# One load for the feed-forward weights, and ScalarE's two loads issued behind a wait for x

## The chip, the cores and the metric

The kernel runs on all eight cores of one Trainium2 chip, in one launch. Each core works on one of the eight batch entries (256 rows of 256 features, fp32) and holds its own copy of every weight; no core talks to another. The metric is the device time in microseconds, which is that of the slowest core.

## The reference

A block of three parts, each with a residual connection and a layer norm in front. The first and the third are the same feed-forward part (`f` and `b` in the kernel) with the same weights, the second is attention with low-rank queries and keys (`q`).

```
x = x + 0.5 * ffn(layernorm(x))
x = x + attention(layernorm(x))
x = x + 0.5 * ffn(layernorm(x))

ffn(x):  logits = sigmoid(x @ router_W.T), each repeated twice, + biases      (64 columns from 32)
         the 8 largest of each row are kept, scaled to a sum of 8             (gating)
         out = x @ base_W.T + 2 * ((x @ A.T) * gating) @ B.T

attention(x):  q_a = x @ w_qa.T (192);  q = rmsnorm(q_a) @ w_qb.T   (16 heads of 128 + 64)
               ckv = x @ w_kva.T (64 + 64); keys and values from rmsnorm of the first 64
               rotary on the 64-wide parts, causal softmax, out @ w_o.T
```

## The kernel before

The 256 rows are two tiles of 128 rows (t = 0 and 1), one row to a partition. Every engine runs a list of stages written out by hand (`ORDER`, lines 63 to 111): a word such as `gate_f.1.4` is stage, row tile, step. An engine works through its list in order and waits on semaphores inside the stages, so a wait holds up all that stands behind it on that engine.

Loads are issued by two engines. SyncE issues fifteen before its first store, in this order (lines 294 to 308): x, the identity (the front of `consts`), the feed-forward weights `fw` in two transfers, `qkv_wt`, the first four heads of `qb_nope`, `wk_raw`, two pieces of `rotary_raw`, the rest of `consts`, the rest of `qb_nope` in two, and so on to `wo_t`. `fw` has 2 x 352 columns in each partition: 96 for router and A (`0:RA`) and 256 for base_W (`RA:FW`), twice, because the 256 input features are two blocks of 128. The first transfer takes the 96 columns of both blocks (`route_w_loaded`), the second the 256 (`base_w_loaded`); so each moves two separate pieces in each partition. ScalarE issues two loads right after it has warmed up its table (lines 477 to 480): `gains`, which holds the biases of the router and the gains of the two rms norms, and `lora_t`, which holds B.

Who uses them at the start of the kernel:

- VectorE (list on line 91): the statistics of x (`norm_f`, line 551 waits for x), x minus its mean (`shift_f`, line 525), then `gains.0.0` (lines 530 to 534, which wait for `gains` and the identity and write `gdiag`), then the gate of both row tiles (`gate_f`, lines 557 to 591, step by step; step 2 adds the biases), then `center.0.0` (line 541, which takes the mean out of `qkv_wt`), then `add_f` (line 597, the residual, x1).
- TensorE (line 65): `fill` (matmuls on constants), the transposes of the shifted x (`turn_x_f`, line 766), `route_f` for both tiles (line 794, router and A), `gains.0.0` (line 771, needs `gdiag`), `base_f.0.0` (line 805), `center.0.0` (line 785, waits for `qkv_wt` and for the copy of the gains' bank), then `turn_h_f`, `base_f.1.0` and `lora_f` (line 815, with `lora_t`); after them `absorb` (line 866), `turn_x_q`, `qkv` (line 838) and `center.0.1` (line 785 again, on `fw`).
- ScalarE (line 80): the copies of the transposes (`turn_x_f`, line 400), the exponentials of the gate (line 387), the copy of the gains' bank (line 381), `turn_h_f`; then `turn_x_q.0.0`, `rotary_w.0.0` (line 429, waits for the first piece of `rotary_raw`), `turn_x_q.1.0`.
- GpSimd: the reciprocal roots of the norms; it issues no loads.

The rest of the kernel (queries, keys, scores, softmax, values, projection, second feed-forward) follows from `center.0.1` on and is not touched.

Of the kernel before, what the change touches and what calls it, by code (L numbers as in the profile page):

```python
# [19 lines left out]
RA = NR + R  # L20
FW = RA + H
# [100 lines left out]
def build(nc, x, consts_in, gains_in, ffn_w, lora_b, qkv_w, wk, qb_nope_in, rotary_in, wv, wo_t_in, out):  # L122
    ctx = ExitStack()
    with ctx:
        def sb(name, shape, dt=F32):
            return ctx.enter_context(nc.sbuf_tensor(name, shape, dt))

        def sem(name):
            return ctx.enter_context(nc.semaphore(name))
# [8 lines left out]
        fw = sb("fw", [P, KH, FW])  # L138
# [93 lines left out]

        x_loaded, gains_loaded = sem("x_loaded"), sem("gains_loaded")
        ident_loaded, tables_loaded = sem("ident_loaded"), sem("tables_loaded")
        route_w_loaded, base_w_loaded, lora_loaded, qkv_w_loaded = sem("route_w_loaded"), sem("base_w_loaded"), sem("lora_loaded"), sem("qkv_w_loaded")
        wk_loaded = sem("wk_loaded")

        qb_nope_loaded = [sem(f"qb_nope_loaded{n}") for n in range(len(LOADS))]
# [25 lines left out]
        def tile_cols(t):  # L264
            return slice(t * P, (t + 1) * P)
# [23 lines left out]
        @block.sync  # L289
        def _(sp):  # L290
            def load(dst, src, s):
                sp.dma_start(dst, src).then_inc(s, 16)  # L292

            load(x_sb[:], x, x_loaded)
            load(consts[:, 0:C_MASK], consts_in[:, 0:C_MASK], ident_loaded)
            load(fw[:, :, 0:RA], ffn_w[:, :, 0:RA], route_w_loaded)
            load(fw[:, :, RA:FW], ffn_w[:, :, RA:FW], base_w_loaded)
            load(qkv_wt[:], qkv_w, qkv_w_loaded)
            load(qb_nope[:, 0:4], qb_nope_in[:, 0:4], qb_nope_loaded[0])
            load(wk_raw[:], wk, wk_loaded)  # L300
            load(rotary_raw[:, :, 0:4], rotary_in[:, :, 0:4], rotary_loaded[0])
            load(rotary_raw[:, :, 4:8], rotary_in[:, :, 4:8], rotary_loaded[1])
            load(consts[:, C_MASK:C_ALL], consts_in[:, C_MASK:C_ALL], tables_loaded)
            load(qb_nope[:, 4:8], qb_nope_in[:, 4:8], qb_nope_loaded[1])
            load(qb_nope[:, 8:16], qb_nope_in[:, 8:16], qb_nope_loaded[2])
            load(rotary_raw[:, :, 8:16], rotary_in[:, :, 8:16], rotary_loaded[2])
            load(wv_raw[:], wv, wv_loaded)
            load(wo_t[:], wo_t_in, wo_loaded)
            for t in range(NT):
                sp.wait_ge(out_ready, t + 1)  # L310
                sp.dma_start(out[:, t, :], out_sb[:, t, :]).then_inc(stored, 16)
            sp.wait_ge(stored, 16 * NT)
# [65 lines left out]
        def _(act):  # L378
# [84 lines left out]
            def turn_p(t, g):  # L463
                n, _, _ = group(t, g)
                act.wait_ge(probT_psum, n + 1)
                if n >= BUF:
                    act.wait_ge(o_ready, n - BUF + 1)
                nc.scalar.copy(probT[:, n % BUF, :], probT_ps[:]).then_inc(probT_ready, 1)  # L468
# [7 lines left out]

            act.wait_ge(pool_consts, 3)
            nc.scalar.activation(table_warm[:], nhalf[:], ACT.Exp)
            act.dma_start(gains[:], gains_in).then_inc(gains_loaded, 16)
            act.dma_start(lora_t[0:R, :], lora_b).then_inc(lora_loaded, 16)  # L480
            for stage, t, i in stages("scalar"):
# [280 lines left out]
        def _(pe):  # L762
# [10 lines left out]
            def center(i):  # L773

                if i == 0:
                    pe.wait_ge(qkv_w_loaded, 16)
                    pe.wait_ge(gqs_ready, 1)
                else:
                    pe.wait_ge(base_w_loaded, 16)
                    pe.wait_ge(route_w_loaded, 16)  # L780
                    pe.wait_ge(centered, 1)
                w = fw if i else qkv_wt
                cols = w.shape[2]
                for k in range(KH):
                    last = mm(score_ps[0][:, 0:cols], warm_src[:], w[:, k, :], start=(k == 0), stop=(k == KH - 1))  # L785
                last.then_inc(center_psum, 1)

            def route(name, t):
                pe.wait_ge(route_w_loaded, 16)
                if name == "b":  # L790
                    pe.wait_ge(centered, 2)
                pe.wait_ge(ln[name]["xT_ready"], t + 1)
                for k in range(KH):
                    last = mm(side_ps[name][t][:, ROUTE_AT:ROUTE_AT + RA], ln[name]["xT"][:, k, tile_cols(t)], ffn_weights[name][:, k, 0:RA],
                              start=(k == 0), stop=(k == KH - 1))
                last.then_inc(ffn[name]["route_ready"], 1)

            def base(name, t):

                pe.wait_ge(base_w_loaded, 16)  # L800
                if name == "b":
                    pe.wait_ge(centered, 2)
                pe.wait_ge(ln[name]["xT_ready"], t + 1)
                for k in range(KH):
                    mm(sum_ps[name][t][:, 0:H], ln[name]["xT"][:, k, tile_cols(t)], ffn_weights[name][:, k, RA:FW], start=(k == 0), stop=False)  # L805
# [128 lines left out]
            def turn_p(t, g):  # L934
                n, _, _ = group(t, g)
                pe.wait_ge(prob_ready, n + 1)
                if n:
                    pe.wait_ge(probT_ready, n)
                else:

                    pe.wait_ge(kc_ready, NT)
                for j in range(BANK // P):
                    last = turn(probT_ps[:, j * P:(j + 1) * P], prob[:, n % BUF, j * P:(j + 1) * P])
                last.then_inc(probT_psum, 1)
# [47 lines left out]
            for stage, t, i in stages("tensor"):  # L992
                if stage == "gains":
                    query_gains()
                if stage == "center":
                    center(i)
# [4 lines left out]
                if stage in ("route_f", "route_b"):  # L1001
                    route(stage[-1], t)
                if stage in ("base_f", "base_b"):
                    base(stage[-1], t)
# [93 lines left out]
```

## Time and profile before

| | |
|---|---|
| median of three runs | 80.15 us (80.1 to 82.39) |
| the profiled execution | 79.93 us |
| its span, slowest core | 78.1 us (cores 0 and 7) |
| spans of all cores 0 to 7 | 78.1, 76.9, 77.8, 77.9, 77.6, 76.1, 77.6, 78.1 us |
| busy share of the span | TensorE 91%, VectorE 67%, ScalarE 60%, GpSimd 34% |
| chain that ended last, by engine | TensorE 72%, DMA 9%, VectorE 5%, issue 4%, ScalarE 3%, SyncE's queue 3% |
| granted TensorE clock, core 7 | full in all 40 slices |

The span is counted from the first to the last instruction of a core; some 1.8 us of the profiled execution lie around it. The chain that ended last is followed back from the last instruction, at each step to what released it. A DMA in that chain runs from the start of its issue to its landing, so it holds the time in the queue as well as the transfer. Instants below are microseconds from the start of the span.

### The profile page before, as it was taken

The numbers are of one execution on the slowest core, as the hardware profiler recorded it, in microseconds if no ns is written. First come the engines' busy times: TensorE is split into PE (matmuls) and PEld (weight loads), VectorE is DVE, ScalarE is ACT, GpSimd is POOL, SyncE is SP. The second block draws the span as 40 slices with busy tenths as digits, with TensorE's granted clock in tenths as the row PEclk, the third lists the DMA queues.
The fourth block names the chain that finished last, engine by engine and source line by source line (L and its number), as shares of the span: only waits on it lengthen the run. The fifth ranks groups of instructions, "written<-read, shape, count | busy, mean of one in ns | idle before, by whom it ended". The sixth has DMA issues, their size and how long they took to land.

```text
span 78.1 us, 1858 instructions; the slowest of 8 cores (76.1 to 78.1 us)
## 1 busy us (share of the span) xinstructions
PE 71.5 (91%) x610; PEld 59.1 (76%) x610; DVE 52.1 (67%) x228; ACT 47.0 (60%) x140; POOL 26.4 (34%) x52
## 2 busy tenths in 40 slices
PE   4999899999999899899999999999999999978930
PEld 4987665867778787659898779799988997948610
DVE  0091896658999066372858999999969669653830
ACT  6103411565657755885999999995988685512010
POOL 5045000599767977517330305300005200004000
PEclk9999999999999999999999999999999999999999
DMA  1779987999999820000000000000000000000011
GB/s 22 208 138 278 280 193 134 301 312 334 274 342 375 369 117 17 0 4 0 0 4 0 8 0 0 0 4 8 0 0 0 0 0 0 8 0 0 0 67 67
DMA packets 3321, 7.56 MB, mean 97 GB/s; under 512 B 560, under 2 KB 1904, under 8 KB 3184
## 3 DMA queue, kind: packets, MB, share of 16 engines
q1 hardware_dynamic: 3088, 7.31, 31.2%
q10 hardware_dynamic: 224, 0.13, 0.7%
q8 instruction: 5, 0.08, 0.4%
q14 instruction: 4, 0.03, 0.1%
HBM read 7.18 MB, written 0.26 MB: 95 GB/s over the span
## 4 chain that ended last, share of the span: by engine, by line
PE 72%; DMA 9%; DVE 5%; issue 4%; ACT 3%; SPq 3%; ACTq 0%
PE bank L766 15%; PE bank L930 11%; PE bank L900 9%; DMA qkv_wt<-in_qkv_w 9%; PE bank L961 7%; PE bank L866 6%; PE bank L881 5%; PE bank L976 4%; PE bank L805 3%; PE bank L785 3%; PE bank L815 3%; PE bank L838 3%; SPq L292 3%; PE bank L979 2%; ACT qb_nope L459 1%
## 5 line engine op out<-in xcount | busy, mean ns | idle before, releaser
L459 ACT ACTIVATE qb_nope<-qb_nope,low 128x128 f32<-128x128 f32 (+1 forms) x32 | 14.3, 449 | 0.3 <-DVE low L682 0.2
L682 DVE CUSTOM_DVE_ANT_0 qb_nope<-bank,consts 128x128 f32<-128x128 f32 (+1 forms) x32 | 9.8, 354 | 3.5 <-issue 3.5
L364 POOL TENSOR_TENSOR qnat<-qr 128x256 f32<-128x256 f32 x8 | 5.9, 733 | 9.3 <-DVE qr L671 9.3
L468 ACT COPY probT<-bank 128x512 f32<-128x512 f32 x12 | 7.1, 593 | 2.3 <-PE bank L766 2.1
L697 DVE TENSOR_TENSOR qb_nope<-qb_nope,inv 128x512 f32<-128x512 f32 x12 | 8.0, 684 | 0.1
L360 POOL TENSOR_TENSOR qr<-qnat,consts 128x256 f32<-128x256 f32 x8 | 6.4, 806 | 4.7 <-ACT qnat L442 4.7
L766 PE MATMUL bank<-consts,qb_nope 128*128 128x128 f32 x48 | 7.4, 277 | 0.2 <-DVE qb_nope L697 0.2
L442 ACT ACTIVATE qnat<-bank,rms 128x512 f32<-128x512 f32 x8 | 5.5, 686 | 3.0 <-PE bank L900 3.0
L331 POOL TENSOR_SCALAR b_var<-b_mv 128x1 f32<-128x1 f32 x2 | 0.8, 424 | 18.6 <-DVE b_mv L555 18.6
L900 PE MATMUL bank<-wq_hi,qlT 128*128 128x512 f32 x16 | 6.9, 433 | 0.0
L961 PE MATMUL bank<-probT,kc 128*64 128x128 f32 x96 | 6.3, 277 | 0.0
L900 PE MATMUL bank<-wq_lo,qlT 128*128 128x512 f32 x16 | 6.3, 395 | 0.0
L766 PEld LDWEIGHTS bank<-consts,qb_nope 128*128 128x128 f32 x48 | 5.3, 140 | 1.2 <-issue 0.7
L459 ACT ACTIVATION_READ_ACCUMULATOR qb_nope<-qb_nope,low 128x1 f32 x32 | 6.1, 191 | 0.0
L961 PEld LDWEIGHTS bank<-probT,kc 128*64 128x64 f32 x96 | 5.3, 137 | 0.9 <-issue 0.5
L984 PE MATMUL bank<-warm_src 128*128 128x128 f32 x20 | 4.8, 429 | 1.1 <-POOL rms_eps L319 1.1
L866 PEld LDWEIGHTS bank<-wk_raw,qb_nope 128*64 128x64 f32 x128 | 4.3, 137 | 1.7 <-issue 1.7
L866 PE MATMUL bank<-wk_raw,qb_nope 128*64 128x64 f32 x128 | 5.2, 227 | 0.2 <-issue 0.2
L984 PEld LDWEIGHTS bank<-warm_src 128*128 128x128 f32 x20 | 4.5, 331 | 1.0 <-POOL rms_eps L319 1.0
L766 PE MATMUL bank<-consts,qnat 128*128 128x128 f32 x32 | 4.9, 277 | 0.3 <-DVE qT_lo L645 0.3
L353 POOL TENSOR_TENSOR wq_lo<-rotary_raw,wq_hi 128x512 fp32r<-128x512 f32 x4 | 5.0, 1272 | 0.4 <-ACT wq_hi L429 0.4
L930 PE MATMUL bank<-keyT_hi,qT_hi 128*128 128x256 f32 x16 | 5.0, 312 | 0.0
(150 smaller groups left out, 179.8 us busy)
## 6 DMA issues: line engine op xcount, KB each, us to landing
wo_t<-in_wo_t SPq DMA_DIRECT2D x1, 2048.0 KB, 18.1
qb_nope<-in_qb_nope SPq DMA_DIRECT2D x2, 384.0 KB, 9.5
qb_nope<-in_qb_nope SPq DMA_DIRECT2D x1, 768.0 KB, 11.8
wk_raw<-in_wk SPq DMA_DIRECT2D x1, 512.0 KB, 9.2
rotary_raw<-in_rotary SPq DMA_DIRECT2D x2, 256.0 KB, 9.8
rotary_raw<-in_rotary SPq DMA_DIRECT2D x1, 512.0 KB, 13.0
wv_raw<-in_wv SPq DMA_DIRECT2D x1, 512.0 KB, 13.8
qkv_wt<-in_qkv_w SPq DMA_DIRECT2D x1, 320.0 KB, 7.0
```

The source lines that it names most:

```text
L360: nc.gpsimd.tensor_tensor(qr1[:, n % 2], qnat[:, n % QBUF, :, KL:KD], cos_t[:, t, :].unsqueeze(1).broadcast_to([P, HG, DR]), ALU.mult).the ...
L364: nc.gpsimd.tensor_tensor(qnat[:, n % QBUF, :, KL:KD], qr1[:, n % 2], qr2[:, n % 2], ALU.add).then_inc(rot_ready, 1)
L459: last = nc.scalar.activation(prob[:, n % BUF, part], neg[:, n % BUF, part], ACT.Exp, scale=-1.0, bias=low[:, t, h:h + 1], accum_out=den[: ...
L468: nc.scalar.copy(probT[:, n % BUF, :], probT_ps[:]).then_inc(probT_ready, 1)
L682: last = nc.vector.tensor_tensor_reduce(neg[:, n % BUF, part], score_ps[n % 2][:, part], mask[:, S - width:S], 1.0, BIG, ALU.add, ALU.min, ...
L697: nc.vector.tensor_tensor(by_head, by_head, inv[:, t, heads].unsqueeze(2).broadcast_to([P, GROUP[t], width]), ALU.mult).then_inc(prob_read ...
L766: return nc.tensor.transpose(dst, src, ident)
L866: last = mm(bank[two * QT:(two + 1) * QT, at:at + KL], qb_nope[:, h, rows], wk_raw[:, h, :], start=True, stop=True)
L900: last = mm(chunk_ps[:], q, w[:, part, heads, :].rearrange("p h c -> p (h c)"), start=(k == 0), stop=(k == len(parts) - 1))
L930: last = mm(score_ps[n % 2][:, j * width:(j + 1) * width], q[:, h, :], key[:, 0:width], start=(k == 0), stop=(k == len(parts) - 1))
L961: last = mm(o_ps[t][part][two * KL:(two + 1) * KL, pair * P:(pair + 1) * P], kc[:, k, 0:KL], probT[:, n % BUF, j * width + k * P:j * width ...
L984: mm(score_ps[1][:, 0:P], warm_src[:], warm_src[:], start=True, stop=True)
```

## The change

The feed-forward weights come in one transfer, in the place of the two, with one semaphore for all who waited for either. ScalarE waits for x before it issues its two loads. The lists of stages are the same.

```diff
-            load(fw[:, :, 0:RA], ffn_w[:, :, 0:RA], route_w_loaded)
-            load(fw[:, :, RA:FW], ffn_w[:, :, RA:FW], base_w_loaded)
+            load(fw[:], ffn_w, ffn_w_loaded)
...
             nc.scalar.activation(table_warm[:], nhalf[:], ACT.Exp)
+            act.wait_ge(x_loaded, 16)
             act.dma_start(gains[:], gains_in).then_inc(gains_loaded, 16)
             act.dma_start(lora_t[0:R, :], lora_b).then_inc(lora_loaded, 16)
...
                 else:
-                    pe.wait_ge(base_w_loaded, 16)
-                    pe.wait_ge(route_w_loaded, 16)
+                    pe.wait_ge(ffn_w_loaded, 16)
                     pe.wait_ge(centered, 1)
...
             def route(name, t):
-                pe.wait_ge(route_w_loaded, 16)
+                pe.wait_ge(ffn_w_loaded, 16)
...
             def base(name, t):
-                pe.wait_ge(base_w_loaded, 16)
+                pe.wait_ge(ffn_w_loaded, 16)
```

## Rows read from the trace of the kernel before

**Rows 1.** Spans and mean granted clock of the cores: three of eight.

```profile
core 0: 78.1 us, clock 1.000
core 1: 76.9 us, clock 0.995
...
core 7: 78.1 us, clock 1.000
```

**Rows 2.** Chain in order of time, core 7: start us, us, what.

```profile
2.93 6.98 DMA qkv_wt<-in_qkv_w
...
17.86 1.19 PE bank L785 x4
```

**Rows 3.** Chain in order of time, core 0.

```profile
4.56 10.81 DMA rotary_raw<-in_rotary
...
17.96 1.19 PE bank L785 x4
```

**Rows 4.** Timeline, ScalarE, core 0: start us, us, what, [idle before <-releaser].

```profile
15.39 0.62 ACT L429 CAST wq_hi<-rotary_raw 128x512 fp32r<-128x512 f32 x1 [1.45 <-DMA rotary_raw<-in_rotary]
```

**Rows 5.** Timeline, TensorE, core 1: route and lora.

```profile
6.98 1.13 PE L794 MATMUL bank<-fw,f_xT 128*128 128x96 f32 x8 [0.95 <-DMA fw<-in_ffn_w]
...
11.70 1.29 PE L815 MATMUL bank<-lora_t,f_hT 128*128 128x256 f32 x4
```

**Rows 6.** Timeline, TensorE, core 7: route and lora.

```profile
7.06 1.13 PE L794 MATMUL bank<-fw,f_xT 128*128 128x96 f32 x8 [0.16 <-DMA fw<-in_ffn_w]
...
12.22 1.29 PE L815 MATMUL bank<-lora_t,f_hT 128*128 128x256 f32 x4
```

**Rows 7.** Timeline, VectorE, core 7: x landed, gdiag, gate begins.

```profile
4.02 0.43 DVE L551 BATCH_NORM_STATS2 f_st<-x_sb 128x6 f32<-128x256 f32 x1 [4.02 <-DMA x_sb<-in_x]
...
5.63 0.28 DVE L532 TENSOR_SCALAR gdiag<-consts,gains 128x128 f32<-128x128 f32 x1
5.83 0.28 DVE L533 TENSOR_SCALAR gdiag<-consts,gains 128x128 f32<-128x128 f32 x1
8.10 0.18 DVE L562 TENSOR_SCALAR f_den<-f_ex 128x32 f32<-128x32 f32 x1 [1.99 <-ACT f_ex L387]
```

**Rows 8.** Timeline, ScalarE, core 7: copy of the first transpose.

```profile
6.08 0.37 ACT L400 COPY f_xT<-bank 128x256 f32<-128x256 f32 x1 [3.85 <-PE bank L766]
```

**Rows 9.** Timeline, DMA issues of SyncE (SPq) and ScalarE (ACTq), core 7.

```profile
1.03 0.41 ACTq L479 DMA_DIRECT2D gains<-in_gains  x1
1.48 0.52 ACTq L480 DMA_DIRECT2D lora_t<-in_lora_b  x1
1.63 1.26 SPq L292 DMA_DIRECT2D fw<-in_ffn_w  x2
2.93 0.58 SPq L292 DMA_DIRECT2D qkv_wt<-in_qkv_w  x1
```

**Rows 10.** DMA issues, core 7: KB each, us from issue to landing.

```profile
fw<-in_ffn_w SPq DMA_DIRECT2D x1, 256.0 KB, 5.9
...
fw<-in_ffn_w SPq DMA_DIRECT2D x1, 96.0 KB, 5.4
gains<-in_gains ACTq DMA_DIRECT2D x1, 65.0 KB, 3.3
...
lora_t<-in_lora_b ACTq DMA_DIRECT2D x1, 64.0 KB, 4.4
```

**Rows 11.** DMA issues, core 0.

```profile
gains<-in_gains ACTq DMA_DIRECT2D x1, 65.0 KB, 2.5
```

**Rows 12.** Stretches, core 0: us, busy by engine, clock, DMA share, GB/s.

```profile
3.40:5.20 1.80, 1.80 (x10) 1.80 (x10) 1.72 (x9) 0.00 (x0) 0.83 (x2) 1.00 0.52 92
5.20:9.80 4.60, 4.60 (x25) 3.83 (x23) 2.43 (x18) 1.69 (x5) 1.12 (x4) 1.00 0.99 283
```

**Rows 13.** Stretches, core 7.

```profile
3.40:5.20 1.80, 1.80 (x9) 1.56 (x8) 1.14 (x7) 0.00 (x0) 0.28 (x2) 1.00 0.68 96
5.20:9.80 4.60, 4.03 (x21) 3.10 (x20) 2.51 (x18) 1.69 (x5) 1.68 (x5) 1.00 0.96 277
```

More of the change, by code:

```diff
@@ L234, in build @@
         ident_loaded, tables_loaded = sem("ident_loaded"), sem("tables_loaded")
-        route_w_loaded, base_w_loaded, lora_loaded, qkv_w_loaded = sem("route_w_loaded"), sem("base_w_loaded"), sem("lora_loaded"), sem("qkv_w_loaded")
+        ffn_w_loaded, lora_loaded, qkv_w_loaded = sem("ffn_w_loaded"), sem("lora_loaded"), sem("qkv_w_loaded")
         wk_loaded = sem("wk_loaded")
```

## The prediction

> **What bounds the kernel now.** The view of the cores comes first, because the time is that of the slowest and the spans differ by 2 us [rows 1]. Then the chain of waits of several cores, read only up to `center.0.1` (the second time line 785 appears), where the loads stop mattering: on core 7 it begins at 17.86 and the span ends 60.2 us later, on core 0 at 17.96 and 60.1 us [rows 1 to 3]. The rest of the span is almost the same for both, so what the change can win or lose lies in the first 18 us.
>
> There the cores stand behind different loads. On core 7 the chain goes from the issue of `qkv_wt` at 2.93 to its landing 6.98 us later, at 9.91 [rows 2]. On core 0 it is the first piece of `rotary_raw`, issued at 4.56 and landed at 15.37, and the timeline shows ScalarE idle for 1.45 us because of it [rows 3, 4]. `rotary_w.0.0` stands ahead of `turn_x_q.1.0` in ScalarE's list, so the second row tile waits for rotary weights it does not need.
>
> The third limit is the gate. On core 1, `route_f` starts at 6.98, held 0.95 us by `fw`, and `lora_f` at 11.70, so 4.72 us from one to the other [rows 5]. On core 7 it is 7.06 to 12.22, or 5.16 [rows 6]. I read the extra 0.44 us as the lateness of `qkv_wt` on core 7: `center.0.0` stands in front of `turn_h_f` on TensorE. Inside the 4.72 us VectorE steps through both tiles' gates nearly without a pause. On core 7 they begin at 8.10 [rows 7], 1.04 after `route_f`, so without the `qkv_wt` wait `lora_f` comes 4.72 - 1.04 = 3.68 us after the gate begins.
>
> **The change part by part.**
>
> *One issue fewer.* The two issues of `fw` take 1.26 us together, and `qkv_wt`, which also brings both feature blocks in one transfer, takes 0.58 [rows 9]. One issue of that size replaces two, so `qkv_wt` and all later loads leave SyncE 1.26 - 0.58 = about 0.65 us earlier. Whether they land earlier depends on the transfers ahead of them.
>
> *Fewer pieces.* Row by row 352 KB now come as one piece per partition instead of four (two of 384 bytes, two of 1024). From 3.40 to 5.20, when mostly these and `lora_t` are moving, core 0 carries 92 GB/s and core 7 96, with the DMA engines busy 0.52 and 0.68 of the time; from 5.20 to 9.80, with large pieces, they carry 283 and 277 [rows 12, 13]. The slow stretch moves 92 x 1.8 = 166 KB, which at 283 GB/s takes 0.59 us. At best, then, 1.8 - 0.59 = 1.2 us disappear from the queue ahead of `qkv_wt` and `rotary_raw`; at worst none, if the slow stretch comes from something other than piece size. I take 0.9, since the earlier issue alone is worth 0.65 and the rows show idle DMA engines just then.
>
> *Landing of `fw`.* `route_f` now needs the whole. The small part landed 5.4 us after its issue began, the large one 5.9 [rows 10]. With issues at 1.63 and about 2.26 these are 7.03 and 8.2 on core 7. The merged transfer at 277 GB/s needs 1.3 us where the two took the slow stretch and more, so I put it at 5.5 to 6.5, with 8.2 as the far bound. `route_f` cannot start before the copy of the first transpose, which ends at 6.08 + 0.37 = 6.45 [rows 8]. So `fw` is hidden behind x and its transposes, and `route_f` moves from 7.06 to about 6.47. The gate could then begin at 6.47 + 1.04 = 7.51, or 0.59 earlier.
>
> *The wait for x.* ScalarE stands behind x until 4.02 on core 7 [rows 7]. Then come two issues of 0.41 and 0.52 us [rows 9], ending near 5.0. Its next work, the copy at 6.08, came after 3.85 us of idling [rows 8], so ScalarE itself loses nothing, with 1 us to spare. What is late next is `gains`. It was issued at 1.03 and landed 3.3 later, 2.5 on core 0 [rows 9 to 11]; VectorE used it from 5.63. Issued at 4.06, it lands at 7.36 by that 3.3. `gains.0.0` stands in VectorE's list ahead of every gate step: two instructions, 5.63 to 6.11 or 0.48 us [rows 7], which formerly filled an idle hole of 2 us and now do not. The gate begins at 7.36 + 0.06 + 0.48 = 7.90. That is later than the 7.51 that `fw` would allow, yet 0.20 earlier than 8.10. `gains` becomes the bound of the gate. For its price I have 2.5 and 3.3 (lightly loaded queues), 4.4 (`lora_t`, same queue, beside `fw`) and 5.9 (on SyncE's own queue) [rows 10, 11]. I take 3.3, since the queue and size are the same. `lora_t` follows at about 4.52 + 4.4 = 8.9 and is needed only at `lora_f`, near 11.6: hidden, with 2.7 us to spare. TensorE's own `gains.0.0` and the copy on ScalarE follow `gdiag` and end near 9, before `center.0.0` could matter to `turn_h_f`.
>
> That choice of 3.3 is where queues must be weighed. `lora_t`, on ScalarE's queue, landed at 5.9, ahead of the small part of `fw` at 7.03 which SyncE began 0.15 us after it [rows 9, 10]; so ScalarE's loads do not line up behind SyncE's. The Trainium skill, page "DMA: Bandwidth & Descriptors", section "Queues, rings and completion order", says that each DMA engine takes turns between the queues that have work, so a short queue need not wait out a long one. By that rule 3.3 to 4.4 would hold even with SyncE's backlog; strict order of issue would give what SyncE's loads show.
>
> *x itself* shares the DMA engines with two loads fewer until it lands. I count nothing for that; the bounds are 0 and about 0.3 us.
>
> **Sum.** Core 7: gate 0.20 earlier, and the 0.44 us behind `qkv_wt` gone (it would land near 9.0, about when the copy of the gains' bank is done), so `lora_f` at 7.90 + 3.68 = 11.58 instead of 12.22 and 0.64 us saved, to a span of 77.5. Core 0: `rotary_raw` lands 0.9 earlier, all within its 1.45 us of idling, to 77.2. Core 1 follows its gate and stays below 77. Slowest core: 78.1 - 0.64 = 77.46. Against the profiled execution, 79.93 - 0.64 = 79.3; the median of the runs is 0.2 above that execution, so **79.5 us**, with 78.9 to 80.0 as this case's own range.
>
> **The rivals.**
>
> *Gains late (slower).* The wait at `fw` is replaced by a longer one at `gains`. Core 7 breaks even when `lora_f` stays at 12.22, which puts the gate at 8.54 and the landing of `gains` at 8.0, 3.94 us after issue. With `lora_t`'s 4.4 it lands at 8.46, the gate begins at 9.0, and the time is 80.15 + 0.46 = 80.6; with 5.9 it is 82.1. For it: the backlog is deepest just then, with DMA share 0.96 and 0.99 [rows 12, 13]. Against it: the separate queue. The same page and section say that a semaphore's increment lands only after all earlier writes of its DMA engine, on any queue; by that, `gains` would also pay for SyncE's pieces in flight. No row here separates that.
>
> *Loads no faster.* If the slow stretch is not about pieces, `rotary_raw` lands where it did, core 0 keeps 78.1, and the time stays at 80.15, whatever core 7 gains. For it: `rotary_raw` took 10.81 us, far more than 0.65 of issue could explain [rows 3].
>
> *The whole `fw` late.* The first consumer pays for a transfer it needs only a quarter of. At the far bound of 8.2 the gate begins at 9.24 and `lora_f` at 12.92: 0.7 worse, 80.85. It decides from 7.5 on. Against it: the change takes 0.65 us of issue and two loads out of the queue ahead.
>
> *More than forecast.* x 0.3 earlier, `gains` in 2.5, `rotary_raw` 1.2 earlier: the gate begins near 7.2, `lora_f` at 10.9, core 7 saves 1.3 and core 0 1.2, which gives 78.9. Only with further help in the rest of the span does it reach 78.5.
>
> **How the numbers follow.** Forecast 0.46, gains late 0.18, loads no faster 0.16, `fw` late 0.08, more than forecast 0.12. The range runs from 78.4 (below the best case) to 80.8 (gains late by `lora_t`'s price, `fw` late at its bound), leaving out the expensive end of gains late and the luckiest loads. A difference of 2%, 1.6 us, is about what a measurement of this kernel tells from none. Faster by that means under 78.55: 0.09, from the last rival. Slower means over 81.75: 0.06, from `gains` taking 5.5 us and more. Within 2%: 0.85.
>
> **What would show it.** One issue of `fw` near 0.6 us, `qkv_wt` issued near 2.3; over 200 GB/s from 3.4 to 5.2; `route_f` at 6.5 on core 7, waiting for the transpose and not for a DMA; VectorE waiting for `gains` at line 532, landing near 7.4; `center.0.0` no longer idle for `qkv_wt`; less than 0.7 us of idling of ScalarE at line 429 on core 0. A landing of `gains` after 8.0, or `rotary_raw` still at 15.4, would prove the forecast wrong.

## The result

The changed kernel is slower. Its median is 86.45 us over four executions (86.26 to 87.21) where the kernel before gave 80.3 us: a ratio of 1.079, with a 95% interval of 1.071 to 1.088. The forecast was 79.5 us, and the range 78.4 to 80.8; the time lies 5.65 us above its end. The profiled execution took 86.3 us. Some executions on eight cores come out longer than the rest at a lower clock, whatever the kernel, and every ratio here leaves them out.

First the cores, three of eight [answers to rows 1]: span, and mean granted clock.

```profile
core 0: 83.3 us, clock 0.959
...
core 2: 84.5 us, clock 0.935
...
core 7: 83.8 us, clock 0.951
```

Every core lost 5 to 8 us, and no core has its full clock any more. Some lines of code stand one lower than before (the copies of the transposes at 399, `route_f` at 793, `lora_f` at 814). Then the profile page of the changed kernel (core 2): the slices of TensorE's busy share and of its clock, and the chain by line.

```profile
PE   5983209999999999998999999999999999996950
...
PEclk9999555559999999999999999999999999999998
...
PE bank L766 14%; DMA gains<-in_gains 10%; PE bank L929 10%; PE bank L899 9%; PE bank L960 6%; PE bank L804 6%; PE bank L880 5%; PE bank L865 4%; PE bank L784 4%; PE bank L975 4%; DMA x_sb<-in_x 3%; PE bank L814 3%; PE bank L837 3%; PE bank L978 2%; PE bank L771 1%
```

A hole of TensorE in slices 4 to 6, half the clock in slices 5 to 9, and a new entry in the chain: the load of `gains`, 10% of the span, where no load of `gains` stood before. The chain of waits of core 7 (start, us, what) says how they hang together [answers to rows 2]:

```profile
0.73 2.77 DMA x_sb<-in_x
...
3.52 8.51 DMA gains<-in_gains
...
12.05 0.28 DVE gdiag L532
12.33 0.21 DVE gdiag L533
...
12.59 1.22 PE bank L771 x2
13.81 1.71 PE bank L804 x4
15.51 2.13 PE bank L784 x4
```

x, then the issue of `gains` that waited for it, then 8.51 us of that load, then a string of TensorE work that takes up to twice as long as before. The timeline of the same core has the steps of the forecast [answers to rows 6, 7, 9]:

```profile
1.64 0.42 SPq L292 DMA_DIRECT2D fw<-in_ffn_w  x1
2.10 0.43 SPq L292 DMA_DIRECT2D qkv_wt<-in_qkv_w  x1
...
3.05 0.43 SPq L292 DMA_DIRECT2D wk_raw<-in_wk  x1
...
3.52 0.37 ACTq L479 DMA_DIRECT2D gains<-in_gains  x1
...
7.03 1.13 PE L793 MATMUL bank<-fw,f_xT 128*128 128x96 f32 x8 [1.25 <-DMA fw<-in_ffn_w]
...
12.05 0.28 DVE L532 TENSOR_SCALAR gdiag<-consts,gains 128x128 f32<-128x128 f32 x1 [6.83 <-DMA gains<-in_gains]
...
12.45 0.17 DVE L562 TENSOR_SCALAR f_den<-f_ex 128x32 f32<-128x32 f32 x1
...
18.64 1.29 PE L814 MATMUL bank<-lora_t,f_hT 128*128 128x256 f32 x4
```

The gate begins at 12.45, where it had begun at 8.10 [rows 7], and `lora_f` at 18.64 instead of 12.22 [rows 6]. Over the eight cores the second `center` (`center.0.1`) starts at a median of 24.4 instead of 17.7: 6.6 us lost, and a loss of about the same size, 6.15 us, in the time.

*Why `gains` took 8.5 us.* It lines up. The DMA issues of core 7 with the KB and the us from issue to landing, and the DMA queues, first from 3.5 to 7.5, then from 7.5 to 9.5 (packets, MB, share; q1 is SyncE's queue, q10 ScalarE's):

```profile
wk_raw<-in_wk SPq DMA_DIRECT2D x1, 512.0 KB, 8.7
...
qb_nope<-in_qb_nope SPq DMA_DIRECT2D x1, 384.0 KB, 7.3
fw<-in_ffn_w SPq DMA_DIRECT2D x1, 352.0 KB, 5.4
qkv_wt<-in_qkv_w SPq DMA_DIRECT2D x1, 320.0 KB, 6.4
...
gains<-in_gains ACTq DMA_DIRECT2D x1, 65.0 KB, 8.5
```

```profile
q1 hardware_dynamic: 376, 0.96, 96.6%
...
q1 hardware_dynamic: 154, 0.46, 81.9%
q10 hardware_dynamic: 59, 0.03, 6.8%
```

With the instants of issue, `fw` lands at 7.0, `qkv_wt` at 8.5, the first `qb_nope` (issued 2.58) at 9.9, `wk_raw` at 11.75, `gains` at 12.0: the order of their issue, across both queues. For 4 us after `gains` was issued ScalarE's queue moved not one packet. From then on its packets move beside SyncE's: 59 by 9.5, and all 224 that this queue moves in the whole kernel, those of `lora_t` among them, by 12.0. So what lines up is the start and the landing; in between the packets of the two queues mix.

*What the hole did to the clock.* Stretches of core 7 (us, busy of TensorE, its weight loads, VectorE, ScalarE, GpSimd, granted clock, DMA share, GB/s):

```profile
8.00:10.00 2.00, 0.17 (x2) 0.00 (x0) 0.00 (x0) 0.33 (x2) 0.00 (x0) 1.00 0.99 285
10.00:12.00 2.00, 0.00 (x0) 0.00 (x0) 0.00 (x0) 0.00 (x0) 0.00 (x0) 0.71 1.04 367
12.00:14.00 2.00, 1.42 (x3) 1.18 (x4) 1.88 (x13) 0.16 (x1) 0.00 (x0) 0.50 1.09 399
...
16.00:18.00 2.00, 2.00 (x7) 1.28 (x6) 0.32 (x1) 0.14 (x1) 0.00 (x0) 0.59 0.99 266
```

TensorE has nothing to do between `route_f` and `gdiag`; within that hole the clock falls from its upper level (1.00, 2.4 GHz) to the lower (0.50, 1.2 GHz), and it stays there after work has resumed, until 16 to 18. In TensorE's timeline the matmuls of `gains.0.0`, `base_f` and `center.0.0` now take 1.22, 1.91 and 2.34 us (1.22, 1.71 and 2.13 of the chain). Before, on the same core:

```profile
8.02 0.62 PE L771 MATMUL bank<-gdiag,warm_src 128*128 128x256 f32 x2
8.48 1.03 PE L805 MATMUL bank<-fw,f_xT 128*128 128x256 f32 x4
9.96 1.34 PE L785 MATMUL bank<-qkv_wt,warm_src 128*128 128x320 f32 x4 [0.44 <-DMA qkv_wt<-in_qkv_w]
```

### The profile page after: what moved, and what is told of

The parts are those of the page before. It is cut to its first block, busy times and chain, and to the rows that moved or that the text cites. A ratio compares the mean times of both kernels' runs of the same rounds, so it can differ in the third digit from the quotient of the medians.

```text
span 84.5 us, 1857 instructions; the slowest of 8 cores (83.0 to 84.5 us)
## 1 busy us (share of the span) xinstructions
PE 73.4 (87%) x610; PEld 60.7 (72%) x610; DVE 52.5 (62%) x228; ACT 46.9 (56%) x140; POOL 26.5 (31%) x52
## 4 chain that ended last, share of the span: by engine, by line
PE 70%; DMA 14%; DVE 6%; ACT 4%; issue 3%; ACTq 0%
PE bank L766 14%; DMA gains<-in_gains 10%; PE bank L929 10%; PE bank L899 9%; PE bank L960 6%; PE bank L804 6%; PE bank L880 5%; PE bank L865 4%; PE bank L784 4%; PE bank L975 4%; DMA x_sb<-in_x 3%; PE bank L814 3%; PE bank L837 3%; PE bank L978 2%; PE bank L771 1%
## 6 DMA issues: line engine op xcount, KB each, us to landing
qb_nope<-in_qb_nope SPq DMA_DIRECT2D x1, 768.0 KB, 14.1
```

## The experiments

Theory **order**: loads are served in the order of issue, whichever engine issues them, so a load issued after x waits for all that SyncE has issued by then. Theory **queue**: ScalarE's queue is slow by itself, or the wait costs ScalarE's own work. Theory **clock**: part of the loss is TensorE at half its clock, not the late gate. And the merge may have a price of its own.

### Each part alone

The merge without the wait (from the changed kernel):

```diff
-            act.wait_ge(x_loaded, 16)
             act.dma_start(gains[:], gains_in).then_inc(gains_loaded, 16)
```

> The changed kernel without ScalarE's wait for x: the feed-forward weights still come in one transfer, gains and lora_t are issued at once. If the wait is what costs (gains take their turn behind everything issued earlier, on either queue), gains land near 4.4 as before, the gate begins near 8 and the time is 79.5 to 81. If the merged transfer, which landed 6.1 us after its issue and held route_f on core 2, is a large part of the loss, the gate begins near 9 and the time is 81.5 to 83.

Measured: 82.69 us, 1.024 [1.010, 1.037]. `gains` lands at 3.9 to 4.4 again, but `fw` at 6.9 to 8.1, and `route_f` starts at 7.0 to 8.15 where the first transfer alone had let it start at 6.0 to 7.1. Core 0, which had stood behind `rotary_raw` [rows 3, 4], gained: its span is 76.9 instead of 78.1, and ScalarE no longer waits there. The slowest are cores 4 and 1, at 80.6 and 79.3. `route_f` and a stretch of core 1, then of core 7 (78.0):

```profile
7.74 1.97 PE L792 MATMUL bank<-fw,f_xT 128*128 128x96 f32 x8 [1.44 <-DMA fw<-in_ffn_w]
...
8.00:10.00 2.00, 2.00 (x10) 1.91 (x10) 0.71 (x3) 0.54 (x2) 0.00 (x0) 0.50 1.01 302
```

```profile
8.15 1.13 PE L792 MATMUL bank<-fw,f_xT 128*128 128x96 f32 x8 [1.57 <-DMA fw<-in_ffn_w]
...
8.00:10.00 2.00, 1.85 (x12) 1.76 (x13) 0.74 (x4) 0.80 (x3) 0.00 (x0) 1.00 0.85 249
```

Core 1 starts `route_f` earlier, after a shorter hole, yet takes 1.97 us for it against 1.13, because its clock had gone down and that of core 7 had not. Core 4, with a hole of 2.01 us, lost its clock too.

The wait without the merge (from the kernel before):

```diff
+            act.wait_ge(x_loaded, 16)
             act.dma_start(gains[:], gains_in).then_inc(gains_loaded, 16)
```

> The kernel before with ScalarE's wait for x alone: the feed-forward weights in two transfers. If the wait is the whole loss: gains land near 12, the TensorE clock falls to 0.5 while TensorE waits, time 85.5 to 87. If the merged transfer's lateness is needed for the loss, 81 to 83. SyncE issues its later loads some 0.7 us later here than in the changed kernel, so fewer bytes stand ahead of gains: by the order of issue gains may land up to 2 us earlier, which would give 83.5 to 85.5.

Measured: 85.72 us, 1.067 [1.056, 1.077]. `gains` took 5.0 to 8.2 us to land. Issues and DMA issues of core 0, the slowest at 83.9, then of core 3 (80.1):

```profile
3.59 0.43 SPq L292 DMA_DIRECT2D qb_nope<-in_qb_nope  x1
4.06 0.43 SPq L292 DMA_DIRECT2D wk_raw<-in_wk  x1
...
3.64 0.39 ACTq L480 DMA_DIRECT2D gains<-in_gains  x1
...
gains<-in_gains ACTq DMA_DIRECT2D x1, 65.0 KB, 8.2
```

```profile
3.28 0.39 ACTq L480 DMA_DIRECT2D gains<-in_gains  x1
...
3.55 0.43 SPq L292 DMA_DIRECT2D qb_nope<-in_qb_nope  x1
...
gains<-in_gains ACTq DMA_DIRECT2D x1, 65.0 KB, 5.0
```

On core 0 `qb_nope` was issued 0.05 us ahead of `gains`, landed at 11.6 (3.59 + 8.0), and `gains` behind it at 11.8. On the others `gains` was issued ahead of it or within 0.03 us, landed ahead of it too and took 5.0 to 6.7 us. So the merge makes the wait dearer on most cores: it brings SyncE's issues forward (`wk_raw` from 4.06 here on core 0 to 3.05 in the changed kernel on core 7), and then `qb_nope` and `wk_raw`, 896 KB, are issued ahead of `gains` on every core (8.4 to 9.0 us). The time, which is that of the slowest core, shows no more than the two losses added: 1.024 and 1.067 alone, 1.079 together.

### Is it the order of issue?

SyncE's later loads held back until ScalarE has issued its two (from the changed kernel, with a small activation as the mark):

```diff
             load(qkv_wt[:], qkv_w, qkv_w_loaded)
+            sp.wait_ge(gains_issued, 1)
             load(qb_nope[:, 0:4], qb_nope_in[:, 0:4], qb_nope_loaded[0])
...
             act.dma_start(lora_t[0:R, :], lora_b).then_inc(lora_loaded, 16)
+            nc.scalar.activation(issue_mark[:], nhalf[:], ACT.Exp).then_inc(gains_issued, 1)
```

> The changed kernel, with SyncE held after qkv_wt until ScalarE has issued gains and lora_t (near 5.0): the same wait for x, but 1.2 MB fewer issued ahead of gains. If transfers run in the order of their issue on both queues, gains land behind fw and qkv_wt, near 7.5 to 8.5 instead of 12, the clock hardly falls, and the time is 80 to 82.5 (later loads are 2.5 us late). If gains are late for another reason (ScalarE's queue is served last while SyncE's has work, or a fixed delay), they land near 12 again and the time is 86 or more.

Measured: 82.4 us (80.79 to 83.36), without a settled ratio. `gains` takes 4.1 to 5.4 us and lands at 7.7 to 9.1, behind `qkv_wt` and ahead of `qb_nope`. DMA issues of core 7, where `qkv_wt` was issued at 2.10 and `gains` at 3.58:

```profile
qkv_wt<-in_qkv_w SPq DMA_DIRECT2D x1, 320.0 KB, 5.3
...
gains<-in_gains ACTq DMA_DIRECT2D x1, 65.0 KB, 4.1
```

They land at 7.4 and 7.68. The issue itself, its queue and its instant are as in the changed kernel. Two of the four loads issued ahead of it have gone from there, and SyncE's later loads come over 2 us later, behind it.

`gains` issued by SyncE between `wk_raw` and `rotary_raw`, without any wait for x (from the changed kernel; `lora_t` then goes out at once):

```diff
             load(wk_raw[:], wk, wk_loaded)
+            load(gains[:], gains_in, gains_loaded)
...
-            act.wait_ge(x_loaded, 16)
-            act.dma_start(gains[:], gains_in).then_inc(gains_loaded, 16)
```

> The merge alone, with gains issued by SyncE itself, between wk_raw and rotary_raw (near 3.7), and lora_t by ScalarE at once. In the changed kernel gains, issued by ScalarE at 3.4 to 3.9, between the same two loads in time, landed at 12.0 to 12.5 on all cores. If a load takes its place in one order of issue whatever the queue, gains land at 11 to 12.5 here as well and the gate begins near 12. If ScalarE's queue was the slow one, SyncE's lands gains 2 us or more earlier, by 10; if ScalarE's queue was the faster one, later than 13.

Measured, one execution: 87.53 us. Issued at 3.67 to 3.79, `gains` takes 8.2 to 9.7 us, where it took 8.4 to 9.0 on ScalarE's queue; on core 7 it lands at 11.87, 0.2 behind `wk_raw` (3.20 + 8.5):

```profile
wk_raw<-in_wk SPq DMA_DIRECT2D x1, 512.0 KB, 8.5
...
3.67 0.43 SPq L292 DMA_DIRECT2D gains<-in_gains  x1
...
gains<-in_gains SPq DMA_DIRECT2D x1, 65.0 KB, 8.2
```

**Queue** falls: the other queue, and no wait, but the same place in the order gives the same landing. ScalarE's own work lost nothing either: in the changed kernel its first copy on core 7 starts at 5.32, after 3.1 us of idling.

Only `lora_t` waits for x, `gains` is issued at once (from the changed kernel):

```diff
-            act.wait_ge(x_loaded, 16)
             act.dma_start(gains[:], gains_in).then_inc(gains_loaded, 16)
+            act.wait_ge(x_loaded, 16)
             act.dma_start(lora_t[0:R, :], lora_b).then_inc(lora_loaded, 16)
```

> The changed kernel with gains issued at once and only lora_t behind the wait for x. If it is gains that the whole delay hangs on, the gate begins at 8 to 9.5 as with the merge alone, and the time is that kernel's, 82 to 83.2. lora_t then lands near 12 (issue 3.5 and 8.5 to 9 us, as gains did in the changed kernel) where lora_f wants it at 11.8 to 13: 0 to 1 us more, 82 to 84. If a wait in front of any load of ScalarE costs the same, 85.5 or more.

Measured: 82.58 us (81.23 to 83.25 in seven executions), ratio 1.008 [1.005, 1.012], which rests on the three shortest. `lora_t` takes 7.8 to 9.2 us and lands at 11.3 to 12.8, about where `lora_f` wants it (12.0 to 14.1): on five cores `lora_f` waits for it, up to 0.97 us. The load takes about as long as `gains` did behind the same wait; that is cheap only because `lora_t` is needed late.

### How much is the clock?

Fills, matmuls on constants whose result nobody reads, to keep TensorE at work: first four ahead of `route_f` and nine ahead of `gains.0.0`, then five and twenty (the changed kernel otherwise):

```diff
-        fill.0.25 turn_x_f.1.0 route_f.0.0 route_f.1.0 gains.0.0 ...
+        fill.0.25 turn_x_f.1.0 (4 x fill.0.2) route_f.0.0 route_f.1.0 (9 x fill.0.2) gains.0.0 ...
```

> The changed kernel with 13 more matmuls on constants in TensorE's list: 4 ahead of route_f, 9 between route_f and gains.0.0, where TensorE stood idle. Gains still land near 12. If the halved clock is a cost of its own, the granted clock stays at 1.0 (or falls later), gate to lora shrinks from 6.7 us on core 2 to 4 to 5, and the time is 83.5 to 85. If the clock costs nothing beside the late gains, the time stays at 86 to 87.

Measured: 86.8 us (85.24 to 87.72), without a settled ratio and above the 83.5 to 85 expected. The gate begins at 12.0 to 13.1 as in the changed kernel. Cores 1, 4, 5 and 7 keep their clock and go from the gate to `lora_f` in 3.70 us; cores 0, 2, 3 and 6 still fall, to 0.67 to 0.75 from 12 to 16, and need 5.4 us. The spans of the first are 80.9 to 82.0, of the others 82.8 to 83.5. Nine were too few for the hole.

```diff
+        fill.0.25 turn_x_f.1.0 (5 x fill.0.2) route_f.0.0 route_f.1.0 (20 x fill.0.2) gains.0.0 ...
```

> The changed kernel with 5 matmuls on constants ahead of route_f and 20 between route_f and gains.0.0, instead of 4 and 9: enough to reach from route_f to the landing of gains near 12. If the clock is worth 2.3 us (core 7: 83.8 in the changed kernel, 81.5 where 13 fills held its clock), all eight cores stay at 1.0, from gate to lora 3.7 us on each, spans 81 to 82.3, time 83 to 84.2. If the fills cannot hold it, spans stay at 83 to 84.5 and the time at 85 to 87.

Measured: 85.63 us, 1.051 [1.041, 1.061]. All cores of the profiled execution are at 0.995 and more. The time stays above the 83 to 84.2 expected: the slowest core of each execution took 83.2 to 84.9 us, in the profiled one core 1. Core 7, a stretch and TensorE's timeline:

```profile
10.00:12.00 2.00, 2.00 (x20) 2.00 (x20) 0.00 (x0) 0.00 (x0) 0.00 (x0) 1.00 0.81 171
...
14.40 1.03 PE L804 MATMUL bank<-fw,f_xT 128*128 128x256 f32 x4
15.27 1.24 PE L784 MATMUL bank<-qkv_wt,warm_src 128*128 128x320 f32 x4
```

`base_f` and `center.0.0` are back at 1.03 and 1.24 us, the gate still late (12.8 to 13.7, core 1 apart, where x came late and `gains` landed at 15.5). This splits the loss. The median over the cores of the start of `center.0.1` is 17.7 before, 22.4 with the fills, 24.4 in the changed kernel: 4.7 us for the late gate, 2.0 for the clock. The medians of the spans say the same: 77.7, 82.15, 84.05, so 4.45 and 1.9. The share of the clock is rather larger than that: with the fills x happened to land later (3.5 us after its issue in the mean, 2.85 in the changed kernel), and the gate began at a median of 13.2 instead of 12.6. From the gate to `lora_f` it takes 3.7 us on seven cores, against a median of 6.3 in the changed kernel, which is 2.6 us.

The merge alone, with five fills ahead of `route_f`:

```diff
+        fill.0.25 turn_x_f.1.0 (5 x fill.0.2) route_f.0.0 route_f.1.0 gains.0.0 ...
-            act.wait_ge(x_loaded, 16)
```

> The merge alone, with five more matmuls on constants between the transposes and route_f, where TensorE waits for fw. With the merge alone cores 1 and 4 saw the granted clock fall to 0.5 for some 4 us after that wait, and core 4 was the slowest at 80.6. If the fall is what makes the merge slower than before, all cores stay at clock 0.99 or above, spans are 77 to 79.3 and the time is 80 to 81.2. If the late fw alone explains it, the time stays at 82 to 83.

Measured: 80.72 us where the kernel before gave 81.32, 0.993 [0.989, 0.997], although `route_f` starts as late as 7.8 to 9.4. Without the fills the merge had 1.024. So the merge's price is the clock, lost in the wait for the whole `fw`. With that gone no gain of the merge is shown: the kernel before with the same fills comes to 0.989, in the next run.

The same five fills in the kernel before:

```diff
-        fill.0.25 turn_x_f.1.0 route_f.0.0 route_f.1.0 gains.0.0 ...
+        fill.0.25 turn_x_f.1.0 (5 x fill.0.2) route_f.0.0 route_f.1.0 gains.0.0 ...
```

> The kernel before with the same five matmuls on constants ahead of route_f that brought the merge alone from 1.024 to 0.993. In several runs of the kernel before, single cores show a clock of 0.975 to 0.978 and are the slowest of their run (79 to 80.4). If TensorE's wait for fw is behind those, the clocks stay above 0.99 and the ratio is 0.98 to 0.995; where fw has already landed, the fills hold route_f back by up to 0.5 us. If they have another cause, the ratio is 1.0 to 1.01.

Measured: 79.81 us against 80.57, 0.989 [0.984, 0.995]. This is the best version here, ahead of both kernels. The clock of the kernel before was not whole either: its profiled execution shows 0.995 on core 1 [rows 1], and in three of its ten executions beside this run one core went down to 0.978; with the fills none is under 0.988. That the clock is the whole of the gain is not shown: those three executions took 80.48 to 80.87 us, and the other seven 80.33 to 81.0.

### Is the slow stretch from 3.40 to 5.20 about pieces?

The merge alone, with `qkv_wt` issued ahead of `fw`, so that another load stands in the stretch:

```diff
-            load(fw[:], ffn_w, ffn_w_loaded)
             load(qkv_wt[:], qkv_w, qkv_w_loaded)
+            load(fw[:], ffn_w, ffn_w_loaded)
```

> The merge alone, with qkv_wt issued ahead of fw. In the stretch from 3.40 to 5.20 us the kernel with the merge alone still moved only 70 to 224 GB/s by core (mean 136), hardly more than the kernel before (69 to 161, mean 101). If the slow stretch belongs to that time or place in the queue, qkv_wt (one piece of 2560 bytes in each partition) lands 5 to 6.5 us after its issue at 1.64 and the stretch again carries 80 to 220 GB/s. If it belongs to fw, the stretch carries over 230 and qkv_wt lands within 4.5 us. Time 81 to 84, since route_f waits longer for fw.

Measured, one execution: 85.97 us, above the 81 to 84 expected. From 3.40 to 5.20 the cores carry 64 to 168 GB/s, 111 in the mean, where the merge alone has 136, the kernel before 101 and the changed one 145. Core 2:

```profile
3.40:5.20 1.80, 1.42 (x10) 1.25 (x10) 1.32 (x8) 0.00 (x0) 0.49 (x2) 1.00 0.74 64
```

`qkv_wt`, now first, takes 5.4 to 7.5 us, as much as `fw` in its place (5.3 to 6.5 in the merge alone), and `fw` 6.5 to 9.4. The stretch is slow whichever of the two large loads goes first, so `fw` itself is not its main cause. The size of the pieces is not cleared by this, as `fw` comes in whole rows here too. Two kernels above differ by the merge alone, both with ScalarE's wait: without it the stretch carries 88 GB/s in the mean over the cores (45 to 165), with it, in the changed kernel, 145 (96 to 192). Without the wait it is 101 against 136, and with the five fills 106 against 103. The merge brings SyncE's later loads forward as well. What the pieces themselves are worth is not settled by these runs.

The part for `base_f` issued by ScalarE behind `lora_t`, in the kernel before, with `rotary_w.0.0` behind `turn_x_q.1.0`:

```diff
-            load(fw[:, :, RA:FW], ffn_w[:, :, RA:FW], base_w_loaded)
...
+            act.dma_start(fw[:, :, RA:FW], ffn_w[:, :, RA:FW]).then_inc(base_w_loaded, 16)
```

> The kernel before with base_W's part of fw issued by ScalarE after lora_t (no wait for x), and ScalarE's rotary_w.0.0 moved behind turn_x_q.1.0. If transfers run in the order of issue on both queues, the order of landing hardly changes and SyncE's later loads leave 0.65 us earlier; route_f starts at 6 to 7 as before, no core waits for rotary_raw ahead of the second qkv, spans 76 to 77.8, ratio 0.985 to 1.0. If a second queue brings its own delay, base_f or center waits and the ratio is above 1.0.

Measured: 83.84 us, without a settled ratio, and a miss. The small part of `fw` lands 5.6 to 8.0 us after its issue instead of 3.8 to 5.4, `route_f` starts at 7.3 to 9.7, and the stretch carries 55 to 113 GB/s. Six cores lose their clock (0.958 to 0.979). Here the small part, 96 KB, was slowed while 256 KB issued 0.4 us behind it stood on the other queue. On cores 0, 1, 3 and 7 those 256 KB landed behind `qkv_wt`, which SyncE had issued 0.25 us after them (core 7: at 10.7, against 9.0). Order of issue alone would bring neither. What does is open.

## Why the prediction was wrong

*The step that failed first is the price of `gains`.* The forecast took 3.3 us, with 2.5 to 5.9 as bounds; it was 8.4 to 9.0. The wrong turn is the inference that ScalarE's loads do not line up behind SyncE's. It rested on `lora_t` landing ahead of `fw`'s small part, and `lora_t` had been issued 0.15 us earlier [rows 9, 10]: the row fits strict order just as well. A row that separates the two would have had to be a load that SyncE had issued well before. The likely landing was to be read from the neighbours in time, `wk_raw` above all, and not from the load's own earlier landing with little issued ahead of it.

The rule of the Trainium skill (page "DMA: Bandwidth & Descriptors", section "Queues, rings and completion order") that each DMA engine takes turns between the queues that have work was given as support. The measurement decides against that use of it: no packet of ScalarE's queue for 4 us while SyncE's queue was full, and the same landing on either queue. Once its packets move, from 7.5 on, they do mix with SyncE's, so the trace speaks against the rule only for the 4 us before. A completion signal that waits for SyncE's writes in flight, which the prediction named as another way to a late landing, cannot explain those 4 us without a packet either; whether it has a part in the 4.5 us after them no run separates. The section "Issuing engines are not separate DMA queues" of that page of the Trainium skill says that loads of different engines share the same 16 DMA engines whoever issues them, and that a second issuing engine saves only the time of the issue; with that the trace agrees (8.2 to 9.7 us by SyncE, 8.4 to 9.0 by ScalarE).

*The rival "gains late" came out*, beyond its own highest price. Its arithmetic was sound: on core 7, `gains` landed at 12.0, so the gate at 12.5 and, by 3.68 us more, `lora_f` at 16.1; the fills gave 3.70 us. But `lora_f` started at 18.64.

*The remaining 2.5 us on that core are the step that was not there: the clock.* The working said of TensorE's `gains.0.0` and the copy that they end before `center.0.0` could matter. It did not ask what 5 us without work would do to the clock, and the full clock of the table before was that of a kernel with TensorE busy for 91% of the span. The Trainium skill, page "TensorE: Matmul & The Clock Gate", section "Part 1: The HAM clock gate", says that the array drops to half its clock after idling and regains it after sustained work; the rows agree, 1.00 to 0.50 in the hole and back at 16 to 20.

*Fewer pieces* was mis-sized. The stretch from 3.40 to 5.20 rose from 101 to 145 GB/s in the mean, not above 200, and varies between the cores of one kernel more than that (69 to 161 before, 96 to 192 after). The large part of `fw` had landed 5.9 us after its issue [rows 10]; the whole lands 5.4 after on core 7, 4.4 to 6.1 on all. So `route_f` starts at 7.03 on core 7 (forecast 6.47, before 7.06), behind a DMA and not the transpose: the rival "the whole `fw` late" was partly right, and its price lies in the clock of single cores, as the merge with and without fills shows.

*What held:* one issue of 0.42 us in the place of 1.26, `qkv_wt` issued at 2.10 (forecast near 2.3); ScalarE itself loses nothing (its first copy on core 7 starts at 5.32, after 3.1 us of idling); VectorE waits for `gains` at line 532 and `gains` becomes the bound of the gate; the wait for `rotary_raw` on core 0 is gone. (The merge alone shows that best: its core 0 uses the load at 14.33 without waiting, where it had landed at 15.37. The changed kernel needs it only at 20.72.) The allowance for x, 0 to 0.3 us, held at its lower end: landing 2.85 us after its issue in the mean over the cores, 2.89 before.

*What stays open:* what makes the stretch from 3.40 to 5.20 slow, why the loads of two queues were slowed and changed their order in the last experiment, why the fills gain 1% in the kernel before, and by which mechanism the loads come to be served in the order of their issue.

## What to carry to other kernels

A wait placed in front of a small load did not cost that load its own earlier duration here; it cost the landing of all that the other queue had issued in the meantime. So price it by the landings of its neighbours at the new instant of issue, and find who stands behind it. Before trusting a sum, ask of each longer wait how long TensorE idles in it and price the work behind it at half the clock too. A few throw-away matmuls ahead of a wait for a DMA are worth trying: they gained 1% in a kernel whose clock looked full.

## What the runs showed of the hardware

- In these runs a small load on ScalarE's queue landed in its place in the order of issue, SyncE's loads counted in: 65 KB took 2.5 to 3.3 us at 1.03 [rows 9 to 11], 4.1 to 5.4 behind two large loads, 8.4 to 9.0 behind four. On one core `gains` was issued 0.05 us behind a load of 384 KB and landed at 11.8; on the others, issued ahead of that load or within 0.03 us, it landed at 8.3 to 10.3. A load of 256 KB on ScalarE's queue did not keep this order on four cores of eight.
- In the changed kernel TensorE resumed work at 12.5 to 13.0, and the rows show the lower level on to 16 on one core and to 19 on another. It fell in a hole of 1.4 us on one core but not in one of 1.6 us on another (merge alone, cores 1 and 7). Nothing here shows what decides between them.
